# Local attention and gated feed-forward on one core: other banks, another order, and shared tails

## The chip, the cores and the metric

The program runs on one core of a Trainium2 chip, as one launch. The metric is the device time of an execution in microseconds (us); lower is better. Everything is in 32-bit floating point.

## The reference

A chain of four blocks on 4096 tokens of width 256, each followed by a residual sum and a layer norm: a long convolution with gates, a mixture of eight experts, a chunked attention, and a two-layer local transformer. The change touches the last block, and one constant setup in the third. A layer of the last block, cut to what matters:

```python
h = shift_token(x)
q, k, v = split(h @ wqkv)                       # 8 heads of 64
q, k = rotary_xpos(l2norm(q) * qs, l2norm(k) * ksc)
sim = einsum(q * 8, look_around(k))             # windows of 128, and the one before
o = softmax(where(mask, -big, sim)) @ look_around(v)
x = x + o @ wo
h = layernorm(shift_token(x)) * lg + lb
a, g = split(h @ w1 + b1)                       # 682 columns each
x = x + (a * gelu(g)) @ w2 + b2
```

## The kernel before, in words

Each engine runs its own list of instructions in order; counting semaphores (`wait(engine, count, tile)`) tie them together. The order within a tile is written out by hand in each engine's `tile` function. There is no planner.

`window_attention` (L106) works on 32 tiles of 128 tokens, two per loop round with alternating buffers `u`. In tile t, TensorE (PE, `tile` at L591) computes the scores of t in two blocks (`scores`), projects q, k and v of t+1, transposes the probabilities of four pairs of heads (`pT_pair` 0 to 3), projects the scaled values of t-1 (`project_out`, L572), turns q and k of t+1, turns the inverse softmax totals (`turn_inv`, L564), multiplies the probabilities with the values (`values`, L551), and turns the inputs of t+2. VectorE (L448) masks the scores and finds their maxima (`mask_pair`, L411), scales the values of t-1 (`scale_o`, L434), rotates q and k of t+1 (`rotate`, L364 to L377), adds the residual of t-1 (`add_residual`, L440), inverts the totals (L423), normalises k (L394), and copies the turned inverse (L428) and k (L401) out of PSUM. ScalarE (L326) does the exponentials (L309), squares, and the other copies out of PSUM (L294 is q, L316 the probabilities, L299 v). GpSimd computes inverse norms. SP issues the loads and stores; `spread` stores the 8 x 128 inverse to memory (L218) and loads it back spread over the partitions (L222), for the scaling one tile later.

PSUM is full. `ps_v` is shared by the projected v of t+1 and the output projection of t-1. Bank 1 of `ps_T` takes turned inputs, pair 1, turned q and the turned inverse; bank 0 takes pairs 0, 2 and 3 and turned k. So `project_v` (L498) waits for the residual to have read `ps_v`:

```python
wait(pe, y_done, t - 2)          # project_v(t): L499
wait(pe, pT_sb, t, 2)            # turn_inv(t): L567, then qT_sb of t + 1
```

`gated_ffn` (L633) works on 8 groups of 512 tokens in each layer. Per group PE makes six slices of the 682 hidden columns, five of 128 and one of 42 (L918): each slice is one set of matmuls for the gate into `ps_g` and one for the value into `ps_a`. ScalarE applies the gelu (L800), VectorE the product into `hidden` (L866). PE then transposes the normed inputs of the next group (`transposed`, L902) and runs the down projection (L928), four blocks of tokens by six slices, the last with 42 rows. VectorE normalises the next group (L834) between the fifth and the sixth slice's product. At a layer's start SP loads constants, `bias_down` last (L709); GpSimd waits for all of them before the first inverse root (L753). The weights are loaded by `load_ffn_weights` (L626), which SP issues at the start of the attention before.

## Time and profile before

| what | us |
|---|---|
| median of 3 runs | 3326.78 |
| lowest and highest | 3324.0, 3332.95 |
| the profiled execution | 3320.08 |
| its span | 3318.3 |
| PE busy | 2808.3 (85%) |
| VectorE busy | 1713.3 (52%) |
| ScalarE busy | 1110.2 (33%) |
| mean granted clock of PE | 0.946 of full speed |

The span runs from the first to the last instruction of the profiled execution. Busy times are shares of the whole program; the two attention layers and two feed-forwards take its second half, from about 1570 us on. Matmuls overlap in a profile, so the distance between starts says more than a duration. Names in rows: `win_` is the local attention, `ffn_` the feed-forward; PEld is PE's loading of weights. An entry in square brackets at a row's end is the engine's idle time before it, and what ended it.

### The profile page before, as it was taken

The numbers are of one execution on the slowest core, as the hardware profiler recorded it, in microseconds if no ns is written. First come the engines' busy times: TensorE is split into PE (matmuls) and PEld (weight loads), VectorE is DVE, ScalarE is ACT, GpSimd is POOL, SyncE is SP. The second block draws the span as 40 slices with busy tenths as digits, with TensorE's granted clock in tenths as the row PEclk, the third lists the DMA queues.
The fourth block names the chain that finished last, engine by engine and source line by source line (L and its number), as shares of the span: only waits on it lengthen the run. The fifth ranks groups of instructions, "written<-read, shape, count | busy, mean of one in ns | idle before, by whom it ended". The sixth has DMA issues, their size and how long they took to land. (4 is left out here: it accounts for less than half of the span.)

```text
span 3318.3 us, 60912 instructions
## 1 busy us (share of the span) xinstructions
PE 2808.3 (85%) x20072; PEld 1975.9 (60%) x20073; DVE 1713.3 (52%) x4513; ACT 1110.2 (33%) x2546; POOL 664.9 (20%) x678
## 2 busy tenths in 40 slices
PE   4877785999999379997888888699978888886998
PEld 1456675999999256665555555445545555553554
DVE  4764445111111579997666666523236666663343
ACT  1640030222222233332455555411125555552111
POOL 0000030222222023332222222111012222221121
PEclk9989975999999689998999999899989999998999
DMA  2027552555555521111211111211111111111111
GB/s 56 32 80 221 169 160 83 173 185 179 182 181 180 170 81 33 33 33 44 68 45 52 48 52 51 64 46 32 38 61 52 52 46 50 48 48 48 61 51 35
DMA packets 230562, 275.37 MB, mean 83 GB/s; under 512 B 19610, under 2 KB 205235, under 8 KB 230326
## 3 DMA queue, kind: packets, MB, share of 16 engines
q1 hardware_dynamic: 206636, 236.13, 22.5%
q10 hardware_dynamic: 16906, 18.88, 1.9%
q0 software_dynamic: 6912, 18.88, 1.8%
q8 instruction: 72, 1.18, 0.1%
q14 instruction: 36, 0.29, 0.0%
HBM read 233.29 MB, written 40.54 MB: 83 GB/s over the span
## 5 line engine op out<-in xcount | busy, mean ns | idle before, releaser
L271 POOL TENSOR_TENSOR win_inv_norm<-win_norm,win_minus_half 128x8 f32<-128x8 f32 x128 | 232.0, 1831 | 811.1 <-ACT win_probs L309 803.3
L309 ACT ACTIVATE win_probs<-win_masked,win_bias,win_inv_norm 128x256 f32<-128x256 f32 x512 | 302.4, 593 | 90.7 <-DVE win_bias L417 90.7
L411 DVE CUSTOM_DVE_ANT_0 win_masked<-win_ps_s,win_mask 128x256 f32<-128x256 f32 x512 | 196.4, 421 | 164.6 <-issue 96.8
L2360 PEld LDWEIGHTS expert_ps_h<-expert_xT,first_high 128*128 128x128 f32 x2304 | 270.4, 193 | 5.5 <-issue 1.9
L2360 PE MATMUL expert_ps_h<-expert_xT,first_high 128*128 128x128 f32 x2304 | 271.0, 276 | 1.3 <-DVE expert_xT L2324 0.7
L494 PE MATMUL win_ps_qk<-last_w_qkv,win_hT 128*128 128x512 f32 x512 | 260.0, 632 | 1.1 <-issue 1.1
L2379 PE MATMUL expert_ps_y<-first_low,expert_hT 128*128 x1152 | 260.4, 379 | 0.0
L2379 PEld LDWEIGHTS expert_ps_y<-first_low,expert_hT 128*128 128x128 f32 x1152 | 213.3, 190 | 26.1
L800 ACT ACTIVATE ffn_act_g<-ffn_ps_g,ffn_bias_up 128x512 f32<-128x512 f32 x96 | 65.9, 686 | 425.1 <-PE ffn_ps_a L918 425.1
L501 PE MATMUL win_ps_v<-last_w_qkv,win_hT 128*128 128x512 f32 x256 | 126.5, 617 | 81.4 <-DVE win_y L440 81.4
L928 PE MATMUL ffn_ps_y<-last_w_down,ffn_hidden 128*128 128x256 f32 (+1 forms) x768 | 190.5, 394 | 0.0
L918 PE MATMUL ffn_ps_g<-ffn_hT,last_w_up 128*128 128x512 f32 (+1 forms) x384 | 186.0, 607 | 3.3 <-issue 3.3
L2312 ACT ACTIVATE expert_hT<-expert_ps_h 128x512 f32<-128x512 f32 x144 | 86.1, 598 | 283.0 <-PE expert_ps_h L2360 283.0
L918 PE MATMUL ffn_ps_a<-ffn_hT,last_w_up 128*128 128x512 f32 (+1 forms) x384 | 180.7, 593 | 0.0
L316 ACT COPY win_pT<-win_ps_T 128x512 f32<-128x512 f32 x256 | 148.9, 582 | 91.5 <-PE win_ps_T L547 91.4
L866 DVE SCALAR_TENSOR_TENSOR ffn_hidden<-ffn_ps_a,ffn_bias_up,ffn_act_g 128x512 f32<-128x512 f32 x96 | 71.9, 749 | 198.6 <-ACT ffn_act_g L800 198.6
L928 PEld LDWEIGHTS ffn_ps_y<-last_w_down,ffn_hidden 128*128 128x128 f32 (+1 forms) x768 | 135.2, 189 | 52.0 <-issue 38.8
L2324 DVE COPY expert_xT<-expert_ps_x 128x256 f32<-128x256 f32 x72 | 30.6, 425 | 254.9 <-PE expert_ps_x L2349 254.9
L533 PE MATMUL win_ps_s<-win_kT,win_qT 64*128 64x256 f32 x1024 | 147.5, 407 | 11.5 <-DVE win_top L411 10.6
L494 PEld LDWEIGHTS win_ps_qk<-last_w_qkv,win_hT 128*128 128x128 f32 x512 | 89.4, 194 | 109.2 <-issue 109.2
L547 PEld LDWEIGHTS win_ps_T<-win_ident,win_probs 128*128 128x128 f32 x1024 | 122.0, 141 | 45.6 <-issue 35.0
L547 PE MATMUL win_ps_T<-win_ident,win_probs 128*128 128x128 f32 x1024 | 144.6, 274 | 4.4 <-ACT win_probs L309 2.8
(262 smaller groups left out, 5084.7 us busy)
## 6 DMA issues: line engine op xcount, KB each, us to landing
first_high<-expert_up SPq DMA_DIRECT2D x72, 1024.0 KB, 5.1
first_low<-taps_by_start SPq DMA_DIRECT2D x32, 576.0 KB, 5.1
first_low<-taps_by_start ACTq DMA_DIRECT2D x32, 576.0 KB, 5.2
win_inv_wide<-inv_rows SPq DMA_DIRECT2D x128, 128.0 KB, 3.1
first_low<-expert_down SPq DMA_DIRECT2D x8, 1024.0 KB
first_low<-out_rows SPq DMA_DIRECT2D x16, 512.0 KB, 8.5
win_rot<-rotary SPq DMA_DIRECT2D x64, 128.0 KB, 2.1
inner<-win_y SPq DMA_DIRECT2D x64, 128.0 KB, 1.7
```

What stands on the lines that cost most here:

```text
L271: pool.tensor_tensor(inv_norm[u][:, a, :], norm2[:, a, :], minus_half[:, :], ALU.pow)\
L309: act.activation(probs[:, p % 2, j, :], masked[:, p % 2, j, :], ACT.Exp, bias=bias[:, p, j:j + 1], scale=inv_norm[u][:, 0, h:h + 1], accum ...
L316: act.copy(pT[:, p, :, :], ps_T[:, int(p == 1), :, :]).then_inc(pT_sb.sem, 1)
L411: dve.tensor_tensor_reduce(out=masked[:, p % 2, j, :], in0=ps_s[:, j, p % 2, :], in1=mask[:, which, :, :].rearrange("p a k -> p (a k)"), s ...
L494: mm = pe.matmul(ps_qk[:, a, :], hT[u][:, k, :], w_qkv[:, k, a * INNER:(a + 1) * INNER], start=(k == 0), stop=(k == KT - 1))
L501: mm = pe.matmul(ps_v[:, :], hT[u][:, k, :], w_qkv[:, k, 2 * INNER:3 * INNER], start=(k == 0), stop=(k == KT - 1))
L533: mm = pe.matmul(ps_s[:, j, p % 2, :], qT[half, p, :], kT[half, p, :, :].rearrange("d a k -> d (a k)"), start=True, stop=True)
L547: mm = pe.transpose(ps_T[:, int(p == 1), n, :], probs[:, p % 2, n // 2, (n % 2) * P:(n % 2 + 1) * P], ident[:, :])
L918: mm = pe.matmul(bank[0:n, f % 2, :], w_up[:, k, a * HIDDEN + f * P:a * HIDDEN + f * P + n], hT[:, k, :], start=(k == 0), stop=(k == KT - 1))
L928: mm = pe.matmul(ps_y[:, b, (n % 2) * DIM:(n % 2 + 1) * DIM], hidden[0:rows(f), f, n * P:(n + 1) * P], w_down[0:rows(f), f, :], start=(f = ...
L2360: mm = pe.matmul(ps_h[:, u, n, f * P:(f + 1) * P], w_up[u][:, k, cols], xT[u][:, k, :], start=(k == 0), stop=(k == KT - 1))
L2379: mm = pe.matmul(ps_y[:, u, 0:DIM], hT[u][:, f, :], w_down[:, bass.ds((expert * FT + f) * DIM, DIM)], start=(f == 0), stop=(f == FT - 1))
```

## The change

In the attention, the output projection goes to the first two blocks of `ps_o` (the bank of the values); the turned inverse goes to q's bank `ps_qk` and is copied out by ScalarE instead of VectorE; pairs of probabilities alternate between both banks of `ps_T`. Scaling moves between the second and the third mask, and the reciprocal ahead of k's rotation. PE's order changes: pair 0 ahead of k's projection, turning q ahead of pair 2, the inverse ahead of pair 3, v behind it. In the feed-forward, the last 42 columns of gate and value are made in one set of matmuls of 106 columns (value at 0 to 41, gate at 64 to 105, zeros between), the down projection uses all 128 rows of the last slice, padded with zeros, and the next group's transposes move into the middle of the down projection. More loads and a few clears of memory set this up; the pads of the weights are cleared in the chunked attention.

```diff
+        ps_y = ps_o[:, 0:DIM // P, :].rearrange("p a b -> p (a b)")
...
-                    act.copy(pT[:, p, :, :], ps_T[:, int(p == 1), :, :]).then_inc(pT_sb.sem, 1)
+                    act.copy(pT[:, p, :, :], ps_T[:, p % 2, :, :]).then_inc(pT_sb.sem, 1)
+
+                def turned_inv(t, u):
+                    wait(act, inv_ps, t)
+                    wait(act, oT_done, t - 2)
+                    act.copy(inv_turned[u][:, :], ps_qk[0:HEADS, 0, 0:P]).then_inc(inv_sb.sem, 1)
...
                     exps(t, u, 3)
-                    pT_copy(t, 2)
                     if more:
                         turned_q(t + 1)
+                    pT_copy(t, 2)
+                    turned_inv(t, u)
                     pT_copy(t, 3)
...
-                    dve.tensor_tensor(y[u][:, :], ps_v[:, 0:DIM], x_res[u][:, :], ALU.add).then_inc(y_done.sem, 1)
+                    dve.tensor_tensor(y[u][:, :], ps_y, x_res[u][:, :], ALU.add).then_inc(y_done.sem, 1)
...
                     mask_pair(t, u, 1, which)
+                    if not first(t):
+                        scale_o(t - 1, 1 - u, i + u - 1)
                     mask_pair(t, u, 2, which)
                     mask_pair(t, u, 3, which)
-                    if not first(t):
-                        scale_o(t - 1, 1 - u, i + u - 1)
...
                         add_residual(t - 1, 1 - u, i + u - 1)
+                    invert_total(t, u)
                     if more:
                         rotate(t + 1, 1 - u, 1)
-                    invert_total(t, u)
-                    if more:
                         normalise_k(t + 1, 1 - u)
-                    turned_inv(t, u)
-                    if more:
                         turned_k(t + 1, 1 - u)
...
-                    wait(pe, hT_sb, t - 1)
-                    wait(pe, inv_sb, t - 2)
+                    wait(pe, qT_sb, t - 1)
+                    wait(pe, pT_sb, t - 2)
...
+                    if a == 0:
+                        wait(pe, inv_sb, t - 2)
...
-                    wait(pe, y_done, t - 2)
+                    wait(pe, hT_sb, t)
+                    wait(pe, v_sb, t - 1)
...
-                    wait(pe, oT_done, t - 1)
+                    wait(pe, y_done, t - 1)
...
                     wait(pe, inv_done, t)
-                    wait(pe, pT_sb, t, 2)
                     if not last(t):
-                        wait(pe, qT_sb, t + 1)
-                    pe.transpose(ps_T[0:HEADS, 1, 0, :], inv_total[u][:, :], ident[:, :]).then_inc(inv_ps.sem, 1)
+                        wait(pe, sin_done, t + 1, 1)
+                    pe.transpose(ps_qk[0:HEADS, 0, 0:P], inv_total[u][:, :], ident[:, :]).then_inc(inv_ps.sem, 1)
...
                     scores(t, 1)
+                    pT_pair(t, 0, more)
                     if more:
                         project(t + 1, 1 - u, 1)
-                    pT_pair(t, 0, more)
                     pT_pair(t, 1, more)
                     if not first(t):
                         project_out(t - 1)
+                    if more:
+                        turn_q(t + 1)
                     pT_pair(t, 2, more)
+                    turn_inv(t, u)
+                    pT_pair(t, 3, more)
                     if more:
                         project_v(t + 1, 1 - u)
-                        turn_q(t + 1)
-                    pT_pair(t, 3, more)
-                    turn_inv(t, u)
-                    if more:
                         turn_k(t + 1)
                     values(t)
...
+TAIL = HIDDEN - (HT - 1) * P
+G_AT = 64
+UP_TAIL = 2 * (HT - 1) * P
...
-    queue.dma_start(w_up[:, :, :], w1.rearrange("(k p) n -> p k n", p=P)).then_inc(loaded, DMA)
+    rows = w1.rearrange("(k p) n -> p k n", p=P)
+    for a in (0, 1):
+        queue.dma_start(w_up[:, :, a * whole:(a + 1) * whole], rows[:, :, a * HIDDEN:a * HIDDEN + whole]).then_inc(loaded, DMA)
+        queue.dma_start(w_up[:, :, UP_TAIL + a * G_AT:UP_TAIL + a * G_AT + TAIL],
+                        rows[:, :, a * HIDDEN + whole:(a + 1) * HIDDEN]).then_inc(loaded, DMA)
...
+                sp.dma_start(bias_tail[G_AT:G_AT + TAIL, :, :], b1[0:TAIL, :, :]).then_inc(const_in, DMA)
                 sp.dma_start(bias_down[:, :], b2.rearrange("(o d) -> o d", o=1).to_broadcast([P, DIM])).then_inc(const_in, DMA)
...
+                pool.memset(hidden[:, HT - 1, :], 0.0).then_inc(consts_set, 1)
...
-                        for a, bank in ((1, ps_g), (0, ps_a)):
+                        whole = (HT - 1) * P
+                        for cols, bank in ((whole + f * P, ps_g), (f * P, ps_a)) if f < HT - 1 else ((UP_TAIL, ps_a),):
+                            m = P if f < HT - 1 else G_AT + TAIL
...
-                    if more:
-                        transposed(g + 1)
                     for b in (0, 1):
+                        if b == 1 and more:
+                            transposed(g + 1)
...
-                                               hidden[0:rows(f), f, n * P:(n + 1) * P], w_down[0:rows(f), f, :],
+                                               hidden[:, f, n * P:(n + 1) * P], w_down[:, f, :],
...
+                for pad in pads:
+                    pool.memset(pad, 0.0).then_inc(consts_set, 1)
```

## Rows read from the trace of the kernel before

**Rows 1.** The page's head and its part 1: busy us, share of the span, instructions.

```profile
span 3318.3 us, 60912 instructions
...
PE 2808.3 (85%) x20072; PEld 1975.9 (60%) x20073; DVE 1713.3 (52%) x4513; ACT 1110.2 (33%) x2546; POOL 664.9 (20%) x678
```

**Rows 2.** Table by stretches, attention and feed-forward: stretch, length, busy per engine, PE clock, DMA.

```profile
1800.00:2100.00 300.00, 265.11 (x1639) 167.12 (x1638) 205.41 (x660) 161.06 (x437) 74.68 (x52) 1.00 0.16 49
2190.00:2420.00 230.00, 229.67 (x703) 120.04 (x704) 64.97 (x187) 36.83 (x53) 20.22 (x12) 1.00 0.12 37
```

**Rows 3.** Timeline of PE, two attention tiles: start, us, engine, line, operation.

```profile
1797.46 1.13 PE L533 MATMUL win_ps_s<-win_kT,win_qT 64*128 64x256 f32 x8 [0.25 <-DVE win_top L411]
...
1801.36 1.99 PE L577 MATMUL win_ps_v<-last_w_o,win_oT 128*128 128x256 f32 x8
1803.19 0.60 PE L547 MATMUL win_ps_T<-win_ident,win_probs 128*128 128x128 f32 x4
1805.16 1.98 PE L501 MATMUL win_ps_v<-last_w_qkv,win_hT 128*128 128x512 f32 x4 [1.36 <-DVE win_y L440]
1806.98 0.60 PE L512 MATMUL win_ps_T<-win_ident,win_turned 128*128 128x128 f32 x4
1807.41 0.60 PE L547 MATMUL win_ps_T<-win_ident,win_probs 128*128 128x128 f32 x4
...
1808.82 0.66 PE L520 MATMUL win_ps_T<-win_ident,win_k_turned 128*128 128x128 f32 x4
1809.40 1.97 PE L560 MATMUL win_ps_o<-win_pT,win_v 128*64 128x128 f32 x32
...
1832.09 0.49 PE L533 MATMUL win_ps_s<-win_kT,win_qT 64*128 64x256 f32 x2 [0.25 <-DVE win_top L411]
```

**Rows 4.** Timeline of VectorE (DVE) in the same tile.

```profile
1798.65 0.42 DVE L411 CUSTOM_DVE_ANT_0 win_masked<-win_ps_s,win_mask 128x256 f32<-128x256 f32 x1 [1.05 <-ACT win_probs L309]
...
1800.62 0.69 DVE L434 TENSOR_TENSOR win_oT<-win_ps_o,win_inv_wide 128x512 f32<-128x512 f32 x1
...
1801.23 0.68 DVE L364 TENSOR_TENSOR win_by_cos<-win_ps_qk,win_rot_s 128x512 f32<-128x512 f32 x1
...
1804.68 0.42 DVE L440 TENSOR_TENSOR win_y<-win_ps_v,win_x_res 128x256 f32<-128x256 f32 x1
...
1807.00 0.20 DVE L423 RECIPROCAL win_inv_total<-win_total 128x8 f32<-128x8 f32 x1
1807.17 0.69 DVE L394 TENSOR_TENSOR win_k_turned<-win_turned,win_inv_norm 128x512 f32<-128x512 f32 x1
```

**Rows 5.** Timeline of ScalarE (ACT) in the same tile: the copy of q.

```profile
1807.69 0.59 ACT L294 COPY win_qT<-win_ps_T 128x512 f32<-128x512 f32 x1 [2.35 <-PE win_ps_T L512]
```

**Rows 6.** Timeline of PE, end of one group of the feed-forward.

```profile
2283.83 1.91 PE L918 MATMUL ffn_ps_g<-ffn_hT,last_w_up 128*42 128x512 f32 x4
2285.58 1.88 PE L918 MATMUL ffn_ps_a<-ffn_hT,last_w_up 128*42 128x512 f32 x4
2287.51 1.09 PE L902 MATMUL ffn_ps_T<-ffn_ident,ffn_normed 128*128 128x128 f32 x8
2288.44 11.89 PE L928 MATMUL ffn_ps_y<-last_w_down,ffn_hidden 128*128 128x256 f32 x48
2300.26 1.98 PE L918 MATMUL ffn_ps_g<-ffn_hT,last_w_up 128*128 128x512 f32 x4
```

**Rows 7.** Timeline of VectorE in the same group.

```profile
2287.11 0.34 DVE L834 TENSOR_SCALAR ffn_normed<-ffn_x_shift,ffn_mean_var,ffn_rstd 128x128 f32<-128x128 f32 x1
...
2288.21 0.74 DVE L866 SCALAR_TENSOR_TENSOR ffn_hidden<-ffn_ps_a,ffn_bias_up,ffn_act_g 42x512 f32<-42x512 f32 x1 [0.76 <-ACT ffn_act_g L800]
```

**Rows 8.** Timeline of GpSimd (POOL), start of the first feed-forward.

```profile
2156.24 1.01 POOL L753 TENSOR_TENSOR ffn_rstd<-ffn_var_eps,ffn_minus_half 128x4 f32<-128x4 f32 x1 [9.15 <-DMA ffn_bias_down<-b]
```

**Rows 9.** Timeline, last attention tile: the inverse's store and the scaling.

```profile
2134.11 0.29 SPq L218 DMA_DIRECT2D inv_rows<-win_inv_turned  x1
...
2139.08 0.69 DVE L434 TENSOR_TENSOR win_oT<-win_ps_o,win_inv_wide 128x512 f32<-128x512 f32 x1 [5.00 <-DMA win_inv_wide<-inv_rows]
```

More of the change, by code:

```diff
@@ L275, in _ @@
             def _(act):
-                for q in (hT_sb, v_sb, squared, qT_sb, exp_done, pT_sb):
+                for q in (hT_sb, v_sb, squared, qT_sb, exp_done, pT_sb, inv_sb):
                     q.prime(act)
@@ L423, in invert_total @@
                     dve.reciprocal(inv_total[u][:, :], total[u][:, :]).then_inc(inv_done.sem, 1)
-                def turned_inv(t, u):
-                    wait(dve, inv_ps, t)
-                    wait(dve, oT_done, t - 2)
-                    dve.tensor_copy(inv_turned[u][:, :], ps_T[0:HEADS, 1, 0, :]).then_inc(inv_sb.sem, 1)
                 def scale_o(t, u, pair):
@@ L517, in turn_k @@
                     wait(pe, k_done, t)
-                    wait(pe, pT_sb, t - 1)
+                    wait(pe, pT_sb, t - 1, 3)
                     for n in range(PAIRS):
@@ L542, in pT_pair @@
                         wait(pe, hT_sb, t + 1 if more else t)
-                        wait(pe, inv_sb, t - 1)
+                    elif p == 2 or not more:
+                        wait(pe, pT_sb, t, p - 1)
                     else:
-                        wait(pe, pT_sb, t, (1, 3)[p - 2])
+                        wait(pe, qT_sb, t + 1)
                     for n in range(4):
-                        mm = pe.transpose(ps_T[:, int(p == 1), n, :], probs[:, p % 2, n // 2, (n % 2) * P:(n % 2 + 1) * P],
+                        mm = pe.transpose(ps_T[:, p % 2, n, :], probs[:, p % 2, n // 2, (n % 2) * P:(n % 2 + 1) * P],
                                           ident[:, :])
@@ L566, in turn_inv @@
                     wait(pe, inv_done, t)
-                    wait(pe, pT_sb, t, 2)
                     if not last(t):
-                        wait(pe, qT_sb, t + 1)
-                    pe.transpose(ps_T[0:HEADS, 1, 0, :], inv_total[u][:, :], ident[:, :]).then_inc(inv_ps.sem, 1)
+                        wait(pe, sin_done, t + 1, 1)
+                    pe.transpose(ps_qk[0:HEADS, 0, 0:P], inv_total[u][:, :], ident[:, :]).then_inc(inv_ps.sem, 1)
                 def project_out(t):
                     wait(pe, oT_done, t)
-                    if not last(t):
-                        wait(pe, v_sb, t + 1)
                     for n in range(PAIRS):
-                        mm = pe.matmul(ps_v[:, 0:DIM], oT[:, n, :], w_o[:, n, :], start=(n == 0), stop=(n == PAIRS - 1))
+                        mm = pe.matmul(ps_y, oT[:, n, :], w_o[:, n, :], start=(n == 0), stop=(n == PAIRS - 1))
                     mm.then_inc(y_ps.sem, 1)
@@ L623 @@
 PSUM_F32 = 512
+TAIL = HIDDEN - (HT - 1) * P
+G_AT = 64
+UP_TAIL = 2 * (HT - 1) * P
 def load_ffn_weights(queue, w_up, w_down, w1, w2, loaded):
     whole = (HT - 1) * P
-    queue.dma_start(w_up[:, :, :], w1.rearrange("(k p) n -> p k n", p=P)).then_inc(loaded, DMA)
+    rows = w1.rearrange("(k p) n -> p k n", p=P)
[3 more added lines that the diff above has]
+                        rows[:, :, a * HIDDEN + whole:(a + 1) * HIDDEN]).then_inc(loaded, DMA)
     queue.dma_start(w_down[:, 0:HT - 1, :], w2[0:whole, :].rearrange("(f p) d -> p f d", p=P)).then_inc(loaded, DMA)
-    queue.dma_start(w_down[0:HIDDEN - whole, HT - 1, :], w2[whole:HIDDEN, :]).then_inc(loaded, DMA)
+    queue.dma_start(w_down[0:TAIL, HT - 1, :], w2[whole:HIDDEN, :]).then_inc(loaded, DMA)
 def gated_ffn(nc, layer, x_in, x_out, w_up, w_down, weights_in, b1, b2, ln_gain, ln_bias, ident_dram, x_block=None,
@@ L645, in gated_ffn @@
         bias_up = s.sbuf("bias_up", [P, 2, HT])
+        bias_tail = s.sbuf("bias_tail", [P, 2, HT])
         bias_down = s.sbuf("bias_down", [P, DIM])
@@ L686, in rows, with g_rows @@
             return min(P, HIDDEN - f * P)
+        def g_rows(f):
+            return (ps_g[0:P, f % 2, :], act_g[0:P, f % 2, :]) if f < HT - 1 else \
+                (ps_a[G_AT:G_AT + TAIL, f % 2, :], act_g[0:TAIL, f % 2, :])
         with nc.Block() as block:
@@ L905, in _ @@
                 transposed(0)
-                pe.wait_ge(weights_in, 3 * (layer + 1) * DMA)
+                pe.wait_ge(consts_set, 2)
+                pe.wait_ge(weights_in, 6 * (layer + 1) * DMA)
                 def group(g, u, i, more):
@@ L942, in chunk_attention @@
 def chunk_attention(nc, x_in, x_out, w_qkv_dram, w_out_dram, ident_dram, causal_dram, head_mask_dram, cum_dram,
-                    pair_dram, prefetch=None):
+                    pair_dram, pads, prefetch=None):
     with ExitStack() as stack:
```

25 lines of the change are left out of this document (13 added, 12 removed).

## The prediction

> **What bounds the kernel now.** I read the page first: TensorE (PE) is busy for 85% of the span, far ahead of the others [rows 1]. A busy share can hide waits, so the next view is the table by stretches. In the steady part of the local attention PE is busy 265.11 of 300 us, in the steady feed-forward 229.67 of 230, both at a granted clock of 1.00, its full 2.4 GHz [rows 2]. So in the attention a better order can win waiting time back; in the feed-forward only less PE work can help.
>
> The timeline of PE shows attention tiles one by one. From one second block of scores to the same block two tiles later it goes from 1797.46 to 1832.09: 34.63 us, 17.32 a tile. The reader is to see one gap. The third pair of transposed probabilities begins at 1803.19 and needs some 0.43 us (as one does from 1806.98 to 1807.41), but the projection of v begins only at 1805.16; its row names the wait, 1.36 us for VectorE's `win_y` [rows 3]. Output projection and v share the bank `ps_v`, so v waits until the residual has read it.
>
> **The local attention, step by step.** I lay one tile out again in the new order, with the durations of [rows 3], from the start A = 1797.46 of its second scores. What precedes A keeps its order.
>
> Until the third pair PE does the same five blocks as today (scores, k's projection, pairs 0 and 1, output projection), in another order, so I take their sum as it is: 1803.19 - 1797.46 = 5.73 us. Scaled values, which the output projection waits for, now come sooner (below). Behind it come turning q, 0.43, to 6.16, and pair 2, 0.43, to 6.59. Next is the inverse, and here a new wait arises: behind it are queued pair 3, v, k and the values.
>
> The inverse waits for VectorE's reciprocal. Scaling (L434) moves from behind the fourth mask to behind the second. There VectorE stands idle for 1.05 us ahead of the third mask today, so its 0.69 us cost nothing; without that cover they would push all masks back. What it leaves behind is the distance from L434 to L364, 1801.23 - 1800.62 = 0.61 us, by which all later VectorE work is earlier [rows 4]. The residual then begins at 1804.68 - 0.61 - A = 6.61, takes 0.42, and the reciprocal, now right behind it, 0.20: 7.23. PE goes on at 7.28, a stall of 0.7 us. The exponentials that the reciprocal needs were no wait today and keep their place on ScalarE. The copy of q, which pair 3 needs, begins 0.71 us after q's turn (1807.69 - 1806.98) and takes 0.59 [rows 5]: 5.73 + 0.71 + 0.59 = 7.03, covered.
>
> The inverse, one transpose where a pair has four, takes about 0.11, pair 3 some 0.45, v 1.82 (1805.16 to 1806.98): 9.66. Turning k waits for VectorE too. From the residual's start to k's product it is 1807.17 - 1804.68 = 2.49 us today, with the reciprocal in the last 0.17 of it [rows 4]. Taking that out saves nothing if the product then waits for its rotated sum, so I charge the 0.17 again: 6.61 + 2.49 + 0.17 = 9.27, and 0.69 for the product, 9.96. PE starts k at 10.02, a stall of 0.4, and with 0.58 for k (1808.82 to 1809.40) the values at 10.60, against 1809.40 - A = 11.94 today. **Gain: 1.34 us; I take 1.3 for every tile.**
>
> The inverse's copy moves from VectorE to ScalarE. No row shows an 8-row copy there. It lies between 0.2, VectorE's for 8 columns (L423), and 0.59, ScalarE's for 512 [rows 4, 5]. I take 0.3, nearer to its size. ScalarE then has only the copies of pairs 2 and 3 to fit in before the values, some 2.5 us later, so neither end enters the sum.
>
> Tiles with both neighbours: 30 in each of two layers, 60 in all, 78 us. First and last tiles I count as zero, with 3 us either way for the range. Bounds for a tile: with both stalls gone the values start at 9.57, a gain of 2.37 (142 us in all). If scaling pushed the masks back, VectorE would not come 0.61 earlier, and 0.7 is left (42 us).
>
> **The feed-forward.** Today the last slice of 42 columns takes two passes on PE, gate and value, from 2283.83 to the transposes at 2287.51: 3.68 us. The change packs both into one pass of 106 columns. Nothing shows such a pass; the first of the two took 1.75 (to 2285.58), so I take 1.75: a saving of 1.93. The down projection takes 11.82 us (2288.44 to 2300.26) for 48 matmuls, with four slices of 42 rows among them [rows 6]. Padded with zeros, all have one shape. The output projection gives its price: eight matmuls of the same 256 columns in 1.83 us [rows 3], 0.215 each if 0.11 go to the change of work. 48 are 10.32, a saving of 1.50, or 0.375 for each slice that changed the shape.
>
> What is late next: the value of the last slice. The up part ends at 2283.83 + 1.75 = 2285.58, and ten matmuls of the down projection later, at 2287.73, PE needs the padded slice. VectorE still has eight normalisations of the next group ahead of it; the last begins at 2287.11 (0.34), so the product begins near 2287.40, takes 0.74 and ends at 2288.14 [rows 7]. PE stalls 0.45. The next group's transposes move behind the first half of the down projection; they keep their work, and the second half, over 5 us, covers ScalarE's copy of them; without it that copy would stand on the path in every group. **Gain: 1.93 + 1.50 - 0.45 = 2.98 a group; 16 groups give 47.7 us.** Bounds: 3.43 without the stall (55 us); 2.2 if the 106-column pass costs two changes of shape at 0.375 (36 us).
>
> The rows show a changed shape to cost 0.375 us a slice [rows 6]. The Trainium skill has a rule for it: in TensorEngine Tiling (Array Packing), section Key Properties, a change of the tiling mode drains TensorE. The modes it lists are of 32 and 64 rows or columns, so by the rule 106 columns change nothing and the gain is 2.98; by the row, with changes on both sides, it is 2.2. No row decides between them.
>
> **Small additions.** One more load stands ahead of `bias_down` on SP's queue in each feed-forward. GpSimd waited 9.15 us, to 2156.24, for `bias_down` before the first inverse root, and the first group depends on it [rows 8]. An issue took 0.29 us in [rows 9]; these are larger, so I take 0.5: 1 us for both layers. Three more weight loads per layer hold SP back ahead of the third tile's inputs, wanted a tile later; the weights are wanted a whole attention stage later. GpSimd clears pads while everybody waits for constants. These two I count as nothing; without that cover, some 1 us each.
>
> **Sum.** 78 + 47.7 - 1 = 124.7 us. The profiled execution took 3320.08 us, 1.8 above its span [rows 1]; the median of the runs, 3326.78, is 6.7 above it. On the profile 3195.4, on the median 3202.
>
> **Rivals.** *Scaling pushes the masks back*: the third mask then follows the scaling and not the scores. For it: VectorE works in order. Against: the 1.05 us free there. It gives 42 + 47.7 - 1 = 88.7 us, 3238.
>
> *The new stalls do not arise*, because reciprocal and k come sooner than I lay out. Against: the residual ahead of them needs the output projection first. It gives 142 + 55 - 1 = 196 us, 3131.
>
> *Slower: the inverse comes late.* Its way through memory, from the issue of its store to the scaling, took 2139.08 - 2134.11 = 4.97 us [rows 9]. The scaling now asks for it earlier, in front of two masks, so lateness there would hold masks, exponentials and PE alike. The copy ends near 8.1 after A, the store goes out at 8.4, and scaling could start at 13.4. It is wanted when the next tile's second mask has ended, near its own A at 16.0, so 2.6 us are spare. The attention loses from 2.6 + 1.3 = 3.9 us more delay a tile, the kernel from 2.6 + 124.7/60 = 4.7. At 6 us more it is 60 x 3.4 - 124.7 = 79 slower, 3406. Against: the way would have to double.
>
> *The change does not do what it says*: v keeps waiting, now for the copy of the v before it. Then the feed-forward's part alone is left, 3280. Against: that copy is a tile old.
>
> **How the numbers follow.** Forecast 0.72, pushed masks 0.12, no stalls 0.08, feed-forward alone 0.05, late inverse 0.03. The likeliest gives 3202. Its own bounds (60 tiles at 1.0 to 1.9, groups at 2.5 to 3.4, edges 3) reach from 3156 to 3231; for eight in ten I add the pushed masks with a few us and leave the others out: 3158 to 3243. All cases but the last are faster by over 0.3% (10 us, about what a measurement of this kernel tells from no change): faster 0.95, same 0.02 for a late inverse that just eats the gain and for what I overlook, slower 0.03.
>
> **What would show it.** Right: v no longer waits for `win_y`; a tile takes about 16.0 us; PE idles some 0.7 us ahead of the inverse and 0.4 ahead of k; the 42-row shape is gone, and a group is some 3 us shorter with a short wait for `ffn_hidden`. Wrong: third masks that begin behind the scaling, `win_oT` waiting for `inv_wide`, or a drain on both sides of the 106-column pass.

## The result, and the profile after

| what | before | after |
|---|---|---|
| median of 4 runs each, measured together (us) | 3325.39 | 3181.71 |
| lowest and highest (us) | 3319.99, 3332.95 | 3179.38, 3192.13 |
| the profiled execution (us) | 3320.08 | 3180.22 |
| its span (us) | 3318.3 | 3178.4 |

The ratio is 0.9572, with a 95% interval of 0.9544 to 0.9601: 144 us faster. The forecast was 3202 us, 20 us too slow, with a range of 3158 to 3243 that holds the result.

The page of the changed kernel, its part 1; it answers to [rows 1]:

```profile
PE 2724.4 (86%) x20008; PEld 1964.7 (62%) x20009; DVE 1694.6 (53%) x4449; ACT 1127.2 (35%) x2610; POOL 670.1 (21%) x682
```

PE is busy for 83.9 us less than before and the span is 139.9 us shorter, so some 56 us of idle time on PE went too. The busy share, 86%, says neither.

The timeline of PE, two steady attention tiles of the changed kernel, from one second block of scores (L535) to the same block two tiles later; it answers to [rows 3]:

```profile
1791.37 1.13 PE L535 MATMUL win_ps_s<-win_kT,win_qT 64*128 64x256 f32 x8
...
1795.08 1.89 PE L577 MATMUL win_ps_o<-last_w_o,win_oT 128*128 128x256 f32 x8
1796.81 0.63 PE L514 MATMUL win_ps_T<-win_ident,win_turned 128*128 128x128 f32 x4
1797.28 0.60 PE L550 MATMUL win_ps_T<-win_ident,win_probs 128*128 128x128 f32 x4
1798.58 0.27 PE L572 MATMUL win_ps_qk<-win_ident,win_inv_total 128*8 128x128 f32 x1 [0.70 <-DVE win_inv_total L430]
...
1799.24 1.88 PE L503 MATMUL win_ps_v<-last_w_qkv,win_hT 128*128 128x512 f32 x4
1801.38 0.65 PE L522 MATMUL win_ps_T<-win_ident,win_k_turned 128*128 128x128 f32 x4 [0.26 <-DVE win_k_turned L401]
1801.96 1.97 PE L563 MATMUL win_ps_o<-win_pT,win_v 128*64 128x128 f32 x32
...
1823.38 1.13 PE L535 MATMUL win_ps_s<-win_kT,win_qT 64*128 64x256 f32 x8
```

From 1791.37 to 1823.38 are 32.01 us, 16.0 a tile, where [rows 3] had 34.63. The projection of v (L503) names no wait any more; its 1.36 us for the residual are gone. Two shorter waits took its place, 0.70 us ahead of the inverse and 0.26 ahead of k. The inverse had waited before too, for the copy of q. The timeline of PE before, in the tile of [rows 3]:

```profile
1808.42 0.27 PE L570 MATMUL win_ps_T<-win_ident,win_inv_total 128*8 128x128 f32 x1 [0.41 <-ACT win_qT L294]
```

Over 16 steady tiles (1797.46 to 2074.50 before, 1791.37 to 2047.45 after) PE's idle time falls from 1.98 to 1.08 us a tile. That is 0.90 of the 1.31 us by which a tile is shorter; the other 0.41 is less busy time.

The timeline of VectorE in the same tile, which answers to [rows 4]:

```profile
1791.57 0.69 DVE L436 TENSOR_TENSOR win_oT<-win_ps_o,win_inv_wide 128x512 f32<-128x512 f32 x1
1792.56 0.42 DVE L418 CUSTOM_DVE_ANT_0 win_masked<-win_ps_s,win_mask 128x256 f32<-128x256 f32 x1 [0.30 <-ACT win_probs L310]
...
1797.99 0.42 DVE L442 TENSOR_TENSOR win_y<-win_ps_o,win_x_res 128x256 f32<-128x256 f32 x1
1798.34 0.19 DVE L430 RECIPROCAL win_inv_total<-win_total 128x8 f32<-128x8 f32 x1
```

The scaling (L436) sits in the hole ahead of the third mask, and that hole is down from 1.05 us to 0.30. The third mask begins 1792.56 - 1791.37 = 1.19 us after the second scores, as before (1798.65 - 1797.46): the masks were not pushed back. The reciprocal still stands behind the residual, and PE waits 0.70 us for it.

The timeline of PE, end of one feed-forward group, which answers to [rows 6]:

```profile
2207.22 1.88 PE L940 MATMUL ffn_ps_g<-ffn_hT,last_w_up 128*128 128x512 f32 x4
...
2220.95 1.88 PE L940 MATMUL ffn_ps_g<-ffn_hT,last_w_up 128*128 128x512 f32 x4
2222.67 3.60 PE L940 MATMUL ffn_ps_a<-ffn_hT,last_w_up 128*128 128x512 f32 x8
2226.10 2.32 PE L950 MATMUL ffn_ps_y<-last_w_down,ffn_hidden 128*128 128x256 f32 x10
2228.82 3.29 PE L950 MATMUL ffn_ps_y<-last_w_down,ffn_hidden 128*128 128x256 f32 x14 [0.39 <-DVE ffn_hidden L885]
2231.94 1.04 PE L921 MATMUL ffn_ps_T<-ffn_ident,ffn_normed 128*128 128x128 f32 x8
2232.82 5.35 PE L950 MATMUL ffn_ps_y<-last_w_down,ffn_hidden 128*128 128x256 f32 x24
2238.00 1.88 PE L940 MATMUL ffn_ps_g<-ffn_hT,last_w_up 128*128 128x512 f32 x4
```

A group takes 2238.00 - 2207.22 = 30.78 us, 3.02 less than the 33.80 of before. The row of eight at 2222.67 is the last value pass and the shared tail together: 3.43 us to the down projection, two passes of 1.72 like the one ahead of them (2220.95 to 2222.67). The stall for the last hidden slice is there, after ten matmuls, 0.39 us.

The timeline of VectorE in that group, which answers to [rows 7]:

```profile
2227.77 0.34 DVE L853 TENSOR_SCALAR ffn_normed<-ffn_x_shift,ffn_mean_var,ffn_rstd 128x128 f32<-128x128 f32 x1
2228.03 0.73 DVE L885 SCALAR_TENSOR_TENSOR ffn_hidden<-ffn_ps_a,ffn_bias_up,ffn_act_g 42x512 f32<-42x512 f32 x1
```

The product follows the last normalisation without a gap: VectorE's order, not the gelu, makes PE wait.

Where the 139.9 us of the span went, by the starts of the first scores and of the last residual of each layer (differences before rounding):

| stretch | before | after | difference |
|---|---|---|---|
| start to first scores | 1585.9 | 1579.2 | -6.8 |
| attention, first layer | 557.6 | 515.0 | -42.7 |
| feed-forward, to the next scores | 315.0 | 289.2 | -25.8 |
| attention, second layer | 557.3 | 515.7 | -41.6 |
| feed-forward, to the end | 302.5 | 279.4 | -23.0 |

The changed stages give 133.1 us. The first 6.8 lie ahead of any changed work, and nothing shows them to be an effect of it: the first transposes of the chunked attention begin at 1175.7 before and at 1169.5 after, and in the kernels below, whose code up to there is the same, between 1166.1 and 1177.7.

### The profile page after: what moved, and what is told of

It is laid out like the page before. It is cut to its first block and busy times, and to the rows that moved or that the text cites. A ratio compares the mean times of both kernels' runs of the same rounds, so it can differ in the third digit from the quotient of the medians.

```text
span 3178.4 us, 60888 instructions
## 1 busy us (share of the span) xinstructions
PE 2724.4 (86%) x20008; PEld 1964.7 (62%) x20009; DVE 1694.6 (53%) x4449; ACT 1127.2 (35%) x2610; POOL 670.1 (21%) x682
## 5 line engine op out<-in xcount | busy, mean ns | idle before, releaser
L950 PE MATMUL ffn_ps_y<-last_w_down,ffn_hidden 128*128 128x256 f32 x768 | 174.4, 381 | 5.5 <-DVE ffn_hidden L885 5.5
L950 PEld LDWEIGHTS ffn_ps_y<-last_w_down,ffn_hidden 128*128 128x128 f32 x768 | 143.7, 190 | 36.6 <-DVE ffn_hidden L885 11.1
L550 PE MATMUL win_ps_T<-win_ident,win_probs 128*128 128x128 f32 x1024 | 159.7, 279 | 0.0
L535 PE MATMUL win_ps_s<-win_kT,win_qT 64*128 64x256 f32 x1024 | 147.9, 408 | 11.5 <-DVE win_top L418 10.7
L940 PE MATMUL ffn_ps_g<-ffn_hT,last_w_up 128*128 128x512 f32 x320 | 153.4, 602 | 3.6 <-ACT ffn_hT L805 3.6
L820 ACT ACTIVATE ffn_act_g<-ffn_ps_g,ffn_bias_up 128x512 f32<-128x512 f32 x80 | 55.0, 687 | 284.3 <-PE ffn_ps_a L940 284.3
L2313 POOL DMA_INDIRECT out_rows<-expert_y,first_choice_of x72 | 71.1, 988 | 360.8 <-DVE expert_y L2359 360.8
L2359 DVE COPY expert_y<-expert_ps_y 128x256 f32<-128x256 f32 x72 | 30.6, 425 | 217.8 <-PE expert_ps_y L2403 217.8
```

Source lines behind the costliest of these rows:

```text
L535: mm = pe.matmul(ps_s[:, j, p % 2, :], qT[half, p, :], kT[half, p, :, :].rearrange("d a k -> d (a k)"), start=True, stop=True)
L550: mm = pe.transpose(ps_T[:, p % 2, n, :], probs[:, p % 2, n // 2, (n % 2) * P:(n % 2 + 1) * P], ident[:, :])
L940: mm = pe.matmul(bank[0:m, f % 2, :], w_up[:, k, cols:cols + m], hT[:, k, :], start=(k == 0), stop=(k == KT - 1))
L950: mm = pe.matmul(ps_y[:, b, (n % 2) * DIM:(n % 2 + 1) * DIM], hidden[:, f, n * P:(n + 1) * P], w_down[:, f, :], start=(f == 0), stop=(f == ...
```

## The experiments

Where a time stands without an interval, it is that of one execution; there the readings go by pairs of tiles and by groups, which repeat within 0.03 us in the steady part where no range is given.

**Each half alone.** The first kernel is the one of before with the whole function `window_attention` of the change; its edit is the part of the change's diff from `ps_y` to `turn_k`, in short:

```diff
+        ps_y = ps_o[:, 0:DIM // P, :].rearrange("p a b -> p (a b)")
...
+                    turn_inv(t, u)
+                    pT_pair(t, 3, more)
                     if more:
                         project_v(t + 1, 1 - u)
-                        turn_q(t + 1)
-                    pT_pair(t, 3, more)
-                    turn_inv(t, u)
```

> The new local attention with the feed-forward of before. Theory (waits removed from TensorE's own path): two attention tiles take 32.0 us instead of 34.6, a group of the feed-forward stays at 33.8; the attention layers give some 85 us of the kernel's gain (43 and 42 us by the stages of the two traces), so the kernel takes about 3240 us. Rival (part of the attention's gain belongs to the feed-forward, for instance through the loads that both put on one queue, or the other way round): tiles above 32.5 us a pair, or a gain here and in the feed-forward alone that do not add up to the whole 143 us within some 10 us.

Measured: 3234.14 us against 3321.64, a ratio of 0.9741 [0.9724, 0.9757], 87.5 us; a pair of tiles takes 32.01 us, a group 33.8 as before.

The second is the changed kernel with `window_attention` of before, so that the feed-forward, its loads and its cleared pads alone are new; the edit is the same part the other way round:

```diff
-        ps_y = ps_o[:, 0:DIM // P, :].rearrange("p a b -> p (a b)")
...
-                    turn_inv(t, u)
-                    pT_pair(t, 3, more)
                     if more:
                         project_v(t + 1, 1 - u)
+                        turn_q(t + 1)
+                    pT_pair(t, 3, more)
+                    turn_inv(t, u)
```

> The new feed-forward with the local attention of before. Theory: a group takes 30.8 us instead of 33.8, 16 of them 48 us, tiles stay at 34.6 us a pair; the kernel takes about 3277 us. Rival (the shared tails win little and the rest of the 143 us is elsewhere): a group above 32 us, a kernel above 3295. In the stages ahead of the local attention, where nothing differs, the start of the chunked attention should lie within some 7 us of 1175.7 (before) and 1169.5 (changed), on either side, if their difference is one of executions and not of the change.

Measured: 3274.28 us, a ratio of 0.9858 [0.9842, 0.9875], 47.4 us; a pair takes 34.63, a group 30.78. The halves add up to 134.9 us, beside the 133.1 of the table and the 143.7 of the whole between its medians: 8.8 short, within the 10 us expected. This rules out the rival in which v keeps waiting.

**The scaling behind the masks again.**

```diff
-                    if not first(t):
-                        scale_o(t - 1, 1 - u, i + u - 1)
                     mask_pair(t, u, 2, which)
                     mask_pair(t, u, 3, which)
+                    if not first(t):
+                        scale_o(t - 1, 1 - u, i + u - 1)
```

> The changed kernel with the scaling put back behind the fourth mask. Theory (scaling fills time in which VectorE waits for scores, so all later VectorE work comes 0.6 us sooner): put back, the reciprocal comes about 0.6 us later, TensorE waits about 1.3 us instead of 0.7 ahead of the inverse, a pair of tiles takes 33.2 us instead of 32.0, the kernel some 37 us more. In addition the output projection may wait for the scaling. Rival (scaling between the masks delays the masks, and the gain comes from the banks and TensorE's order alone): 32.0 us a pair or less.

Measured: a pair of 33.08 us, 0.53 more a tile, and 3216.64 us. The timelines of VectorE and, in the second fence, of PE in that kernel:

```profile
1796.21 0.42 DVE L418 CUSTOM_DVE_ANT_0 win_masked<-win_ps_s,win_mask 128x256 f32<-128x256 f32 x1 [1.05 <-ACT win_probs L310]
...
1798.20 0.69 DVE L436 TENSOR_TENSOR win_oT<-win_ps_o,win_inv_wide 128x512 f32<-128x512 f32 x1
```

```profile
1795.02 1.14 PE L535 MATMUL win_ps_s<-win_kT,win_qT 64*128 64x256 f32 x8
...
1801.00 0.65 PE L514 MATMUL win_ps_T<-win_ident,win_turned 128*128 128x128 f32 x4
...
1802.79 0.27 PE L572 MATMUL win_ps_qk<-win_ident,win_inv_total 128*8 128x128 f32 x1 [0.70 <-DVE win_inv_total L430]
```

The hole ahead of the third mask is back at the 1.05 us of [rows 4]. So the scaling was hidden there, and moving it is worth 0.53 of the 1.31 us a tile. The expectation had the place wrong: PE does not wait 1.3 us ahead of the inverse but 0.70, as in the change. The time goes earlier, from the second scores to q's turn, 1801.00 - 1795.02 = 5.98 us instead of 1796.81 - 1791.37 = 5.44: the output projection, which needs the scaled values, and q's turn, which needs VectorE's rotated q, both come later. The rest comes from the banks and the order of PE, not taken apart further.

**The last slice unpadded in the down projection.**

```diff
-    hidden[:, f, n * P:(n + 1) * P], w_down[:, f, :],
+    hidden[0:rows(f), f, n * P:(n + 1) * P], w_down[0:rows(f), f, :],
```

> The changed kernel whose down projection uses only the 42 filled rows of the last slice, as before. Theory (each change of the array's shape costs 0.375 us): four slices a group, a group of 32.3 us instead of 30.8; a part of one of them may hide in the wait for the last slice's product (0.4 us), so 32.0 to 32.3; the kernel 20 to 24 us more. Rival (the saving of the down projection came from moving the transposes into it, not from the shape): a group of 30.8 to 31.1 us.

Measured: a group of 32.10 us, 1.32 more, 0.33 for each of four slices; 3201.56 us. The timeline of PE in that kernel:

```profile
2233.27 3.68 PE L950 MATMUL ffn_ps_y<-last_w_down,ffn_hidden 42*128 42x256 f32 x14 [0.39 <-DVE ffn_hidden L885]
...
2237.81 5.93 PE L950 MATMUL ffn_ps_y<-last_w_down,ffn_hidden 128*128 128x256 f32 x24
2243.67 1.98 PE L940 MATMUL ffn_ps_g<-ffn_hT,last_w_up 128*128 128x512 f32 x4
```

The 24 matmuls of the second half take 5.86 us (to 2243.67), where the changed kernel's take 5.18 (2232.82 to 2238.00). It is the changed shape that costs: the columns, 256 in each, are the same. By the single starts in that trace, the two matmuls of such a slice and the two behind them each begin 0.31 to 0.32 us after the one before, where the others begin 0.216 after.

**The normalisations one slice later**, so that the last hidden product goes ahead of them:

```diff
-                        if f == 4 and more:
+                        if f == 5 and more:
                             normalise(g + 1, 1 - u)
```

> The changed kernel with VectorE's eight normalisations of the next group behind the product of the last slice instead of ahead of it. Theory (the 0.39 us that TensorE waits for the last slice in each group are these normalisations): 30.4 us a group instead of 30.8, the wait gone. Rival (the transposes, now behind the first half of the down projection, then wait for the normalisations): 30.8 us or more, with a wait for the normed inputs.

Measured: a group of 30.12 us, 0.66 less, and 3172.39 us. The timeline of PE in that kernel:

```profile
2226.48 5.34 PE L950 MATMUL ffn_ps_y<-last_w_down,ffn_hidden 128*128 128x256 f32 x24
2231.66 1.04 PE L921 MATMUL ffn_ps_T<-ffn_ident,ffn_normed 128*128 128x128 f32 x8
```

No wait is left, and 24 matmuls take 5.18 us, 0.216 each, as the output projection's price said. In the changed kernel the same 24 take 2231.94 - 2226.10 = 5.84. The stall that its row calls 0.39 costs 0.66.

**The transposes ahead of the down projection**, instead of in its middle:

```diff
+                    if more:
+                        transposed(g + 1)
                     for b in (0, 1):
-                        if b == 1 and more:
-                            transposed(g + 1)
```

> Edit: in the feed-forward of the change the transposes of the next group stand before the down projection of this group, instead of between its two column halves. Theory: the stall of 0.39 us for the hidden layer's last slice sits there because VectorE normalises the next group's rows ahead of that slice; with the transposes first, TensorE waits for those same normalisations one step earlier and has the transposes' own work to cover the last slice. The stall moves from the hidden slice to the transposes and does not go away: a group of 30.5 to 31.5 us (30.78 in the change). Rival: the stall is covered by the transposes, 30.3 us or less.

Measured: a group of 32.23 us, outside both expectations, and 3208.3 us. The timeline of PE in that kernel:

```profile
2205.25 1.09 PE L921 MATMUL ffn_ps_T<-ffn_ident,ffn_normed 128*128 128x128 f32 x8 [1.89 <-DVE ffn_normed L853]
```

The stall moved as the theory had it, and the wait for the hidden slice is gone, but I had its size wrong: PE now waits for all eight normalisations, with no down projection beside them. The named wait is 1.89 us in place of 0.39, 1.50 more; the group is 1.45 longer. So the place in the middle is part of what makes the shared tail pay.

**One more store of the inverse, then three more.** The extra stores go one behind the other, ahead of the reads:

```diff
                     sp.dma_start(inv_rows[u], inv_turned[u][:, :]).then_inc(inv_stored[u], DMA)
-                    sp.wait_ge(inv_stored[u], (pair + 1) * DMA)
+                    sp.wait_ge(inv_stored[u], (pair * HOPS + 1) * DMA)
+                    for hop in range(1, HOPS):
+                        sp.dma_start(inv_rows[u], inv_turned[u][:, :]).then_inc(inv_stored[u], DMA)
+                        sp.wait_ge(inv_stored[u], (pair * HOPS + hop + 1) * DMA)
```

> The changed kernel with the inverse stored to memory twice, one store after the other, before it is loaded back: one more trip of some 1.7 us (start of the store to start of the load in the changed trace, 1799.61 to 1801.33). Theory (scaling has about 2.6 us to spare for the inverse): 32.0 us a pair of tiles as without it. Rival (the inverse is already the last thing that scaling waits for): up to 1.7 us a tile more, 35.4 us a pair.

Measured with two stores: a pair of 32.01 us, no cost, 3185.8 us.

> Edit: the inverse of the sums is stored four times, one after the other, each waiting for the one before, before it is read back. Theory: one extra trip cost nothing, being within the 2.6 us that the inverse has to spare before the scaling; a trip takes 1.7 us by the timeline (store to spreading reads), so three extra ones are 5.1 us, and 2.5 us of it come too late in each tile: pairs of tiles at 36 to 38 us instead of 32.0, some 120 to 170 us on the kernel. Rival: the scaling has much more room than that, or the order shifts by itself, and the pair stays under 33 us.

Measured with four: steady pairs of 33.0 to 34.2 us, 33.6 in the mean, and 3242.4 us; neither expectation. The timeline of SP and, in the second fence, that of VectorE in that kernel:

```profile
1799.41 2.70 SPq L223 DMA_DIRECT2D inv_rows<-win_inv_turned  x3
1803.06 1.26 SPq L227 DMA_DIRECT2D win_inv_wide<-inv_rows  x2
```

```profile
1806.55 0.69 DVE L440 TENSOR_TENSOR win_oT<-win_ps_o,win_inv_wide 128x512 f32<-128x512 f32 x1 [1.12 <-DMA win_inv_wide<-inv_rows]
```

The scaling does wait for the inverse, so the spare time is finite. Three extra trips took 1803.06 - 1799.41 = 3.65 us, 1.22 each, not 1.7. The scaling waits 1.12 us here and 0.9 to 1.8 over the steady tiles, 1.2 in the mean, so the spare time was some 3.65 - 1.2 = 2.4 us, where the prediction had 2.6. Of that wait only 0.8 us a tile reach PE (a pair of 33.6 against 32.0).

**The residual behind the inverse.** This aims at the 0.70 us: the reciprocal no longer stands behind the residual.

```diff
-                    if not first(t):
-                        add_residual(t - 1, 1 - u, i + u - 1)
                     invert_total(t, u)
                     if more:
                         rotate(t + 1, 1 - u, 1)
                         normalise_k(t + 1, 1 - u)
+                    if not first(t):
+                        add_residual(t - 1, 1 - u, i + u - 1)
+                    if more:
                         turned_k(t + 1, 1 - u)
```

> The changed kernel with VectorE's residual behind the product for k, so that the reciprocal follows the norms. Theory (TensorE's 0.70 us ahead of the inverse is VectorE's chain, in which the residual is the last link that could stand elsewhere): the reciprocal and k's rotation come 0.34 us sooner, the wait falls to about 0.36 us, a pair of tiles takes 31.3 us instead of 32.0. Rival (the next thing is as late: the copy of q for pair 3, or the residual itself, for which the values now wait): 31.8 to 32.5 us a pair.

Measured: 3177.72 us, steady pairs of 31.3 to 32.5 us, 31.8 in the mean, so most of the expected gain did not come. PE's wait ahead of the inverse did fall, to 0.29 us. The timelines of VectorE and, in the second fence, of SP in that kernel:

```profile
1806.99 0.69 DVE L436 TENSOR_TENSOR win_oT<-win_ps_o,win_inv_wide 128x512 f32<-128x512 f32 x1 [0.56 <-DMA win_inv_wide<-inv_rows]
```

```profile
1800.54 0.36 SPq L194 DMA_DIRECT2D inner<-win_y  x1
...
1801.55 0.30 SPq L219 DMA_DIRECT2D inv_rows<-win_inv_turned  x1
1803.25 1.25 SPq L223 DMA_DIRECT2D win_inv_wide<-inv_rows  x2
```

The scaling waits for the inverse, 0.56 us here, 0.69 a tile earlier and 0.75 in the mean: the rival of the prediction, the late inverse, brought about by a queue. SP works in order, and the store of y, which now comes later, stands ahead of the store of the inverse. ScalarE's copy of the inverse had ended at 1797.92, 3.6 us before its store was issued; in the changed kernel that takes some 0.4 us.

**Both reorderings together**, the late residual and the late normalisations:

```diff
-                    if not first(t):
-                        add_residual(t - 1, 1 - u, i + u - 1)
                     invert_total(t, u)
...
+                    if not first(t):
+                        add_residual(t - 1, 1 - u, i + u - 1)
...
-                        if f == 4 and more:
+                        if f == 5 and more:
```

> Both orders of VectorE together: the residual behind the product for k, and the last slice's product ahead of the normalisations. Theory: 60 tiles at 0.34 us and 14 groups at 0.39 us, 26 us less than the changed kernel, a ratio to the kernel before of about 0.949 instead of 0.957. Rival (one of them is given back by a new wait): 0.952 or more.

Measured over 5 runs: 3172.07 us against 3317.8, a ratio of 0.9557 [0.9543, 0.9572]; the rival's side. A group takes 30.12 us, but the pairs stay uneven at 31.3 to 32.3, 31.8 in the mean.

**Both, and the inverse first on SP's queue.** In the last tiles the stores follow in the same way.

```diff
                     wait(sp, inv_sb, t)
+                    sp.sem_inc(stepped, 1)
...
-                def step(t, u):
+                def step(t, u, pair):
                     reload(t, u)
+                    spread(t, u, pair)
                     store(t - 1, 1 - u)
                     load_res(t + 1, 1 - u)
```

> Edit: both orders of the run before (residual behind the inverse, normalisations one slice later), and on SyncE's queue the store of the inverse and its two spreading reads stand ahead of the store of y and of the residual's load, instead of behind them (one idle semaphore increment is added on SyncE). Theory: the residual moved behind the inverse did not pay because the store of the inverse then stood on SyncE's queue behind the store of y, which waits for the residual: the store was issued at 1801.55 though the turned inverse was there at about 1798, and the scaling of the next tile waited 0.56 to 0.69 us for it. With the inverse's transfer ahead, it goes out some 3 us earlier, that wait is gone, the masks behind it come 0.6 us earlier, and the pair of tiles takes 31.0 to 31.4 us instead of 31.5 to 32.0; the group of the feed-forward stays at 30.1; the kernel takes about 35 us less than the change, a ratio of 0.944 to 0.949. Rival: the queue's order is not the cause; the scaling still waits, or another wait of the same size takes its place; pairs at 31.5 to 32.0 and a ratio of 0.954 to 0.957.

Measured over 5 runs: 3152.75 us (3150.98 to 3153.85) against 3318.57, a ratio of 0.9503 [0.949, 0.9516]. The timeline of SP, then those of VectorE and of PE, in that kernel:

```profile
1796.43 0.30 SPq L221 DMA_DIRECT2D inv_rows<-win_inv_turned  x1
1797.67 1.25 SPq L225 DMA_DIRECT2D win_inv_wide<-inv_rows  x2
1799.15 0.42 SPq L195 DMA_DIRECT2D inner<-win_y  x1
```

```profile
1804.79 0.69 DVE L436 TENSOR_TENSOR win_oT<-win_ps_o,win_inv_wide 128x512 f32<-128x512 f32 x1
```

```profile
1795.67 0.27 PE L573 MATMUL win_ps_qk<-win_ident,win_inv_total 128*8 128x128 f32 x1 [0.29 <-DVE win_inv_total L430]
```

The scaling names no wait, and pairs are even again, 31.18 us, inside the 31.0 to 31.4 expected: 0.42 less a tile than the change, which is the inverse's wait falling from 0.70 to 0.29. So the queue's order was the cause. The ratio lies a little above the 0.944 to 0.949 expected: of the 34 us that tiles and groups give (60 x 0.42 and 14 x 0.66, since the last group of a layer has no next one), the spans show 29.2. The profiles differ besides by a longer way from the last residual to the first down projection in the first layer (39.7 to 43.0 us) and by a start of the chunked attention 2.2 us later. That way lies between 39.5 and 43.3 us in the kernels here whose transposes stand in the middle of the down projection, and that start between 1166.1 and 1177.7, so neither is put down to the order. The kernel is faster than the change and than both reorderings without the queue's order, 0.9503 against 0.9572 and 0.9557, with intervals that do not touch.

## Why the prediction was right, and where it was off

**The bound.** Right: waiting time in the attention, work on PE in the feed-forward. The halves measured alone give 87.5 and 47.4 us, where the sum had 78 and 47.7 - 1. In the attention 0.90 of the 1.31 us a tile are idle time of PE; the other 0.41 are less busy time, of which the bound said nothing.

**The attention tile.** Right, and almost step by step: values 10.59 us after the second scores, where the layout had 10.60; inverse 7.21 after (7.28), its stall 0.70 (0.7); k 10.01 after (10.02). One step was off and cost nothing: PE reached q's turn 5.44 us after the second scores and not 5.73, but what follows waits for VectorE in either case. That the stall still has the size laid out is luck in part, since the row of pair 2 ends 0.60 us after its start, where the layout had 0.43. The stall ahead of k came out at 0.26 instead of 0.4, since v ended 0.09 later. The gain is 1.31 a tile, 78.6 us in all. The scaling stood in the free time as argued, and without that place the tile loses 0.53, near the 0.61 that the prediction read from VectorE's rows. The copy of the inverse on ScalarE took 0.26 us, estimated at 0.3.

**Edges.** The one term of the sum that failed: first and last tiles were put at zero, 3 us either way. The attention stretches shrank by 84.3 us, 5.7 more than the 60 steady tiles explain. The size is uncertain by a few us: stretches of the changed attention lie between 512.6 and 515.7 us in the kernels here that leave its code as it is. Most of the 5.7 is the last tile of each layer, where the order matters without anything beside it. From its first scores to its last residual it took 2143.51 - 2122.60 = 20.91 us before and 2094.10 - 2075.50 = 18.60 after in the first layer, 19.83 and 18.51 in the second: 2.31 and 1.32 less. The timelines of PE in the first layer's last tile, before and then after:

```profile
2129.83 1.99 PE L577 MATMUL win_ps_v<-last_w_o,win_oT 128*128 128x256 f32 x8 [0.78 <-DVE win_oT L434]
...
2133.03 0.63 PE L547 MATMUL win_ps_T<-win_ident,win_probs 128*128 128x128 f32 x4 [0.77 <-ACT win_pT L316]
```

```profile
2085.10 0.27 PE L572 MATMUL win_ps_qk<-win_ident,win_inv_total 128*8 128x128 f32 x1 [0.67 <-DVE win_inv_total L430]
```

Two waits of 0.78 and 0.77 us became one of 0.67; in the second layer 1.45 and 0.77 became 0.92. Up to the start of the last projection the tile is 1.41 us shorter in the first layer and 2.09 in the second. The last projection itself is no part of the gain: its eight matmuls took 0.90 us less in the first layer, 3.64 to 2.74, and 0.77 more in the second, 3.01 to 3.78, with the clock that was granted (the last section has the rows). The prediction read that end only for the inverse's round trip.

**The feed-forward.** Right in the sum, 3.02 a group against 2.98, and in part by luck, with errors that cancel. The timeline of PE before has the last full value pass just ahead of [rows 6]:

```profile
2282.02 1.88 PE L918 MATMUL ffn_ps_a<-ffn_hT,last_w_up 128*128 128x512 f32 x4
```

The tail: from that pass to what follows the slices PE took 2287.51 - 2282.02 = 5.49 us before and 3.43 after, 2.06 saved instead of 1.93; the entry into the 42-column shape had cost 0.1 that the step overlooked. This is read off the two traces; no run puts the two passes of 42 columns back. The padding: 48 matmuls without a stall are 2 x 5.18 = 10.36 us instead of 11.82, 1.46 saved of the 1.50 forecast, and with it go 0.05 in the transposes and 0.1 in the next group's first pass (1.82 before, 1.72 after). Put back alone, the 42 rows cost 1.32 and not 1.6; that one of the four changes of shape then falls into the stall, where PE is empty anyway, fits but was not tried. The stall: 0.66 in effect, 0.45 forecast. 2.06 + 1.46 + 0.15 - 0.66 = 3.01.

The page TensorEngine Tiling (Array Packing) of the Trainium skill, section Key Properties, says that a change of the tiling mode, and not just of the tile, drains TensorE. The trace agrees with the prediction's reading of it: the pass of 106 columns takes 1.72 us like its neighbours, with no drain on either side. So the count of 2.98 was the right one, and 2.2 was not.

**Bias load.** The two layers' feed-forward stretches together shrank by 48.8 us, 0.5 more than 16 groups give; the 1 us charged does not show. It could not: the way from the last residual to the first down projection alone differs by up to 3.8 us between the kernels here whose transposes stand in the middle of the down projection. The other two additions, counted as nothing, were not taken apart.

**The rivals.** Pushed masks: refuted, the third mask waits for the exponentials and begins 1.19 us after the second scores as before. No stalls: refuted, both are there. Feed-forward alone: refuted by its half. The late inverse did not come with the change, and the two experiments that made it come put the spare time at 2.3 to 2.4 us: 3.65 - 1.2 with four stores; and with the late residual a store 1801.55 - 1790.30 = 11.25 us after the second scores instead of 1799.61 - 1791.37 = 8.24, 3.0 later for a wait of 0.75.

**The size of the miss.** 20.3 us lie between 3202 and 3181.71. The changed stages give 8.4 of them (133.1 against 124.7; the edges are 5.7). 6.8 lie ahead of the changed stages. The rest, about 5, is the step from the profiled execution to the median: the forecast added the 6.7 us that lay between them before, after it is 1.5.

## What to carry to other kernels

When a shared bank or buffer makes an engine wait, lay out one tile in the new order and ask who is late next; here that foretold each new wait, and its named size within 0.2 us. Then look at the queues behind the engines: moving one residual later paid only once the transfer that the next tile needs went ahead of the store of that residual's result. And lay out the last tile too, where nothing covers a wait.

## What the runs showed of the hardware that was not expected

- A short wait in the middle of a row of matmuls costs more than its named length: 0.39 us named, 0.66 in effect. Part of it is the counting, since the named time begins where the row before ends, 2.32 us after its start, while ten matmuls at 0.216 us let an eleventh begin after 2.16. By starts the wait is 2228.82 - 2226.10 - 2.16 = 0.56 us, and the fourteen matmuls behind it take 0.10 more than at 0.216 each.
- The store of the inverse and its way until the reads are issued took 1801.33 - 1799.61 = 1.72 us in the changed kernel, right behind two other transfers on SP's queue, and 1797.67 - 1796.43 = 1.24 where it went out first; repeated stores took 1.22 each. The timeline of SP in the changed kernel:

```profile
1798.61 0.36 SPq L194 DMA_DIRECT2D inner<-win_y  x1
...
1799.61 0.30 SPq L219 DMA_DIRECT2D inv_rows<-win_inv_turned  x1
1801.33 1.25 SPq L223 DMA_DIRECT2D win_inv_wide<-inv_rows  x2
```

- The last projection of a layer, after 3.6 to 4.2 us of idle PE, was granted another clock almost every time, and the time of the same eight matmuls goes with it. In the table by stretches (stretch, length, busy time of five engines, then PE's granted clock) the clock is 0.54 and 0.64 of full speed in the two layers before, after 4.17 and 4.16 us of idle PE; 0.70 and 0.50, the lower level of 1.2 GHz, in the changed kernel, after 3.60 and 3.63; and 1.00 in the second layer of the kernel with the changed attention alone, after 3.56. In the steady attention of before it is 1.00 [rows 2]. Before, then after, then that kernel:

```profile
2139.83:2143.51 3.68, 3.64 (x8) 2.52 (x8) 0.00 (x1) 0.00 (x0) 0.00 (x0) 0.54 0.00 0
3012.77:3015.82 3.05, 3.01 (x8) 1.95 (x8) 0.00 (x0) 0.00 (x0) 0.00 (x0) 0.64 0.00 0
```

```profile
2091.32:2094.10 2.78, 2.74 (x8) 1.74 (x8) 0.00 (x0) 0.00 (x0) 0.00 (x0) 0.70 0.00 0
2895.17:2898.99 3.82, 3.78 (x8) 2.52 (x8) 0.00 (x0) 0.00 (x0) 0.00 (x0) 0.50 0.00 0
```

```profile
2925.95:2927.99 2.04, 1.99 (x8) 1.44 (x8) 0.01 (x1) 0.00 (x0) 0.00 (x0) 1.00 0.00 0
```
